# Four-layer graph network on one core: another way to spread the sorted rows of a tree feed-forward, f32 tables for the picks, and two row buffers moved

## The diff under test

In the tree's first block VectorE now writes, beside x, 16 words that hold 32 bf16 values: each weight as a sum of three bf16 parts, and the node of each level. The sorted block reads the rows in four DMAs, and works by quarters of the tokens: 4 bf16 matmuls turn the 32 values, 4 transposes turn x, and then for each level one bf16 matmul of 512 columns spreads the weight (a one-hot with three ones adds the parts) and one spreads the node. VectorE multiplies x by the first, ScalarE copies the second to `node`; the shifts on 2048 columns and the copies of the leaf are gone. In layer 3 `pick_tab`, `ij` and `hot` (the one-hot of the picks) become f32, while `iota16` stays bf16, and the buffers of SyncE's rows and indices move into slot 1 of the adjacency ring, which nothing else uses by then.

```diff
@@ -1144,6 +1144,10 @@
                 at = sb("fff_at", [P, NT, LEAVES], scope=s1)
                 leaf_sum = sb("leaf_sum", [P, LEAVES], scope=s1)
                 rank_f = sb("rank_f", [P, NT], scope=s1)
+                leaf_n = sb("leaf_n", [P, NT], scope=s1)
+                node_i = sb("node_i", [P, LEVELS, NT], I32, s1)
+                pw_rest = sb("pw_rest", [P, NT, LEVELS], scope=s1)
+                aux = rows[:, :, P:RW].bitcast(BF16)
                 x_mm, ssq_set, rooted, row_cp, scored, step, path_done, g_in, g_out, cnt_done, w_set, wn_turned, wn_cp, iota_set, rank_set, ones_set = (
                     sem(f"fff_{k}", s1) for k in ("x_mm", "ssq_set", "rooted", "row_cp", "scored", "step", "path_done", "g_in", "g_out",
                                                   "cnt_done", "w_set", "wn_turned", "wn_cp", "iota_set", "rank_set", "ones_set"))
@@ -1205,7 +1209,6 @@
                     link = Chain(dve, step)
                     dve.tensor_copy(tri_b[:, :], tri[:, :]).then_inc(ones_set, 1)
                     dve.tensor_copy(ones_b[:, :], ones[:, :]).then_inc(ones_set, 1)
-                    dve.memset(rows[:, :, P + LEVELS + 1:RW], 0.0)
                     dve.memset(on[:, :, 0:1], 1.0)
                     for q in range(4):
                         four = slice(4 * q, 4 * q + 4)
@@ -1232,7 +1235,12 @@
                     dve.wait_ge(iota_set, 2)
                     link(dve.tensor_copy(leaf_f[:, :], leaf_i[:, :]))
                     link(dve.tensor_tensor(at[:, :, :], leaf_hot, leaf_f[:, :].unsqueeze(1).broadcast_to([P, NT, LEAVES]), ALU.mult))
-                    link(dve.tensor_reduce(rows[:, :, P + LEVELS], at[:, :, :], AX, ALU.add))
+                    link(dve.tensor_reduce(leaf_n[:, :], at[:, :, :], AX, ALU.add))
+                    link(dve.tensor_copy(node_i[:, LEVELS - 1, :], leaf_n[:, :]))
+                    for l in range(LEVELS - 1):
+                        ins = dve.tensor_scalar(node_i[:, l, :], node_i[:, LEVELS - 1, :], LEVELS - 1 - l, None, ALU.logical_shift_right)
+                    link(ins)
+                    dve.tensor_copy(aux[:, :, 3 * LEVELS:4 * LEVELS], node_i[:, :, :].rearrange("p l t -> p t l"))
 
                     dve.wait_ge(cnt_done, 1)
                     link(dve.tensor_tensor_scan(leaf_sum[:, :], ones[:, :], bank[4][:, 0:LEAVES], 0.0, ALU.mult, ALU.add))
@@ -1245,7 +1253,11 @@
                     link(dve.tensor_tensor(at[:, :, :], at[:, :, :], leaf_hot, ALU.mult))
                     link(dve.tensor_reduce(rank_f[:, :], at[:, :, :], AX, ALU.add))
                     dve.wait_ge(g_out, 1)
-                    dve.tensor_copy(rows[:, :, P:P + LEVELS], pw[:, :, :])
+                    link(dve.tensor_copy(aux[:, :, 0:LEVELS], pw[:, :, :]))
+                    link(dve.tensor_tensor(pw_rest[:, :, :], pw[:, :, :], aux[:, :, 0:LEVELS], ALU.subtract))
+                    link(dve.tensor_copy(aux[:, :, LEVELS:2 * LEVELS], pw_rest[:, :, :]))
+                    link(dve.tensor_tensor(pw_rest[:, :, :], pw_rest[:, :, :], aux[:, :, LEVELS:2 * LEVELS], ALU.subtract))
+                    dve.tensor_copy(aux[:, :, 2 * LEVELS:3 * LEVELS], pw_rest[:, :, :])
                     dve.tensor_scalar(rank[:, :], rank_f[:, :], 1.0, None, ALU.subtract).then_inc(rank_set, 1)
 
                     for l in range(LEVELS):
@@ -1274,11 +1286,13 @@
                 srt = sb("srt", [P, NT, RW], scope=s2)
                 xsT = hT
 
-                leaf_b = ring[:, 0, :].bitcast(I32)
-                shifted = ring[:, 1:3, :].bitcast(I32)
-                auxT = ring[0:9, 3, :]
-                sel = sb("sel", [9, 9, P], scope=s2)
-                leaf_t = sb("leaf_t", [NT, LEVELS + 1], scope=s2)
+                AUX = 4 * LEVELS
+                ident_b = ring[:, 0, 0:P // 2].bitcast(BF16)
+                auxT = ring[0:AUX, 3, 0:N // 2].bitcast(BF16)
+                sel = sb("sel", [AUX, 2 * LEVELS, P], BF16, s2)
+                which = sb("which", [AUX, 2 * LEVELS], scope=s2)
+                leaf_t = sb("leaf_t", [NT, RW - P], scope=s2)
+                first_leaf = sb("first_leaf", [NT, 1], scope=s2)
                 reach_i = sb("reach_i", [NT, NP], I32, s2)
                 reach = sb("reach", [NT, NP], scope=s2)
                 skip0 = off_diag[0:NT, :]
@@ -1288,15 +1302,19 @@
                 add_n = sb("add_n", [1, NP], I32, s2)
                 t128 = sb("t128", [1, NP], scope=s2)
                 tmp = t128
-                rows_in, leaf_in, turned, aux_turned, cp, aux_cp, io_set, step, reach_set, tile_mm, spread, used_b, sh_set, sh_used, leaf_set = (
-                    sem(f"srt_{k}", s2) for k in ("rows_in", "leaf_in", "turned", "aux_turned", "cp", "aux_cp", "io_set", "step", "reach_set",
-                                                  "tile_mm", "spread", "used_b", "sh_set", "sh_used", "leaf_set"))
+                leaf_in, turned, aux_turned, cp, aux_cp, io_set, consts, step, reach_set, tile_mm, tile_read, spread, used_b, node_mm, node_cp = (
+                    sem(f"srt_{k}", s2) for k in ("leaf_in", "turned", "aux_turned", "cp", "aux_cp", "io_set", "consts", "step", "reach_set",
+                                                  "tile_mm", "tile_read", "spread", "used_b", "node_mm", "node_cp"))
+                rows_in = [sem(f"srt_rows_in{q}", s2) for q in range(4)]
 
                 @block.sync
                 def _(sp):
-                    sp.dma_start(leaf_t[:, :], t_sorted.rearrange("(t p) c -> t p c", p=P)[:, 0, P:P + LEVELS + 1]).then_inc(leaf_in, 16)
-                    sp.dma_start(srt[:, :, :], t_sorted.rearrange("(t p) c -> p t c", p=P)).then_inc(rows_in, 16)
-                    sp.wait_ge(rows_in, 16)
+                    tiles = t_sorted.rearrange("(t p) c -> p t c", p=P)
+                    sp.dma_start(leaf_t[:, :], t_sorted.rearrange("(t p) c -> t p c", p=P)[:, 0, P:RW]).then_inc(leaf_in, 16)
+                    for q in range(4):
+                        sp.dma_start(srt[:, 4 * q:4 * q + 4, :], tiles[:, 4 * q:4 * q + 4, :]).then_inc(rows_in[q], 16)
+                    for q in range(4):
+                        sp.wait_ge(rows_in[q], 16)
 
                 @block.gpsimd
                 def _(pool):
@@ -1309,71 +1327,80 @@
                         pool.iota(add_x[:, at], [[0, PAIRS[l]]], base=l * N, channel_multiplier=0).then_inc(io_set, 1)
                         pool.iota(add_n[:, at], [[0, PAIRS[l]]], base=2 ** l - 1, channel_multiplier=0).then_inc(io_set, 1)
 
+                def node_bank(g):
+                    return bank[7 if g % 2 == 0 else 3]
+
                 @block.tensor
                 def _(pe):
-                    pe.wait_ge(rows_in, 16)
-                    for i in range(NT):
-                        ins = pe.transpose(bank[i // 4][:, (i % 4) * P:(i % 4 + 1) * P], srt[:, i, 0:P], ident[:, :])
-                        if i % 4 == 3:
-                            ins.then_inc(turned, 1)
-                        ins = pe.transpose(bank[4 + i // 4][0:9, (i % 4) * P:(i % 4 + 1) * P], srt[:, i, P:P + 9], ident[:, :])
-                        if i % 4 == 3:
-                            ins.then_inc(aux_turned, 1)
                     pe.wait_ge(reach_set, 1)
-                    pe.wait_ge(cp, 1)
-                    pe.matmul(bank[0][:, 0:NP], skip0[:, :], reach[:, :], start=True, stop=True).then_inc(tile_mm, 1)
-                    pe.wait_ge(aux_cp, 4)
-                    pe.wait_ge(io_set, 4 * LEVELS + 1)
-                    for g in range(4 * 9):
-                        l = 8 if g < 4 else g // 4 - 1
-                        if g >= 4:
-                            pe.wait_ge(used_b, g - 3)
-                        pe.matmul(bank[4 + g % 4][:, :], sel[:, l, :], auxT[:, (g % 4) * CW:(g % 4 + 1) * CW],
-                                  start=True, stop=True).then_inc(spread, 1)
+                    pe.matmul(bank[3][:, 0:NP], skip0[:, :], reach[:, :], start=True, stop=True).then_inc(tile_mm, 1)
+                    pe.wait_ge(consts, 3)
+                    for q in range(4):
+                        pe.wait_ge(rows_in[q], 16)
+                        if q >= 1:
+                            pe.wait_ge(aux_cp, q)
+                        for i in range(4):
+                            ins = pe.matmul(bank[2][0:AUX, i * P:(i + 1) * P], srt[:, 4 * q + i, P:RW].bitcast(BF16), ident_b[:, :],
+                                            start=True, stop=True)
+                        ins.then_inc(aux_turned, 1)
+                        if q >= 2:
+                            pe.wait_ge(cp, q - 1)
+                        for i in range(4):
+                            ins = pe.transpose(bank[q % 2][:, i * P:(i + 1) * P], srt[:, 4 * q + i, 0:P], ident[:, :])
+                        ins.then_inc(turned, 1)
+                        pe.wait_ge(aux_cp, q + 1)
+                        for l in range(LEVELS):
+                            g = q * LEVELS + l
+                            if g >= 3:
```

(69 more changed lines are left out.)

## What the kernel has to compute

```python
def _L1_ffn_ref(x, w1s, b1s, w2s, b2s):
    current = zeros(T)                       # T = 2048, DEPTH = 7
    for _ in range(DEPTH + 1):
        all_nodes.append(current)
        score = einsum('td,td->t', flat_x, w1s[current]) + b1s[current]
        all_logits.append(score)
        current = current * 2 + (sign(score) + 1) / 2 + 1
    path_weights = gelu(abs(stack(all_logits, axis=1)))
    for i in range(DEPTH + 1):
        t_i = einsum('td,tdo->to', flat_x, w2s[all_nodes[i]]) + b2s[all_nodes[i]]
        out = out + t_i * path_weights[:, i][:, None]

def _L3_ffn_ref(x, Wq_pk, pk_keys, Wq, keys_table, values_table, Wo):
    # 8 heads, 128 keys in each of 2 halves, 16 + 16 kept, then the best 16 of the 256 sums
    scores, idx = top_k(sim, 16)
    index = idx[0][..., :, None] + 128 * idx[1][..., None, :]
    final_scores, pk_idx = top_k(scores[0][..., :, None] + scores[1][..., None, :], 16)
    ind = take_along_axis(index, pk_idx) + head * 128 ** 2
    k = einsum('bnhk,bnhkd->bnhd', softmax(final_scores), keys_table[ind])
    v = einsum('bnhk,bnhkd->bnhd', softmax(final_scores), values_table[ind])
    # causal attention of q = x @ Wq on k and v, then @ Wo
```

## Baseline

| | before |
|---|---|
| time, median of 3 | 3845.18 us |
| profiled execution, its own time | 3843.56 us |
| span of the profile | 3842.0 us |
| TensorE matmul busy | 3037.2 us (79%) |
| TensorE weight load busy | 2306.3 us (60%) |
| VectorE busy | 1958.4 us (51%) |
| ScalarE busy | 1448.0 us (38%) |
| GpSimd busy | 2058.3 us (54%) |
| GpSimd's indirect DMAs of layer 3, L1768 | 2024, 951 ns each |

### Its profile

One profiled execution on the slowest core, in us unless ns is written; L12 is line 12 of the kernel. 1 busy time (PEld: TensorE's weight loads), 2 busy tenths in 40 slices (PEclk: granted clock), 3 DMA queues, 4 the chain that ended last, 5 costly groups with the idle time before them and its releaser, 6 DMA issues. The chain is left out here.

```text
span 3842.0 us, 62933 instructions
## 1 busy us (share of the span) xinstructions
PE 3037.2 (79%) x16470; PEld 2306.3 (60%) x16471; DVE 1958.4 (51%) x7499; ACT 1448.0 (38%) x4400; POOL 2058.3 (54%) x2244
## 2 busy tenths in 40 slices
PE   8799668487799777877877887887787787788777
PEld 3343344246355476676666676666677666667666
DVE  6756413567133565455545555546545545554553
ACT  0266212110143344444444444444444444444443
POOL 0000011213100777777777777777777777777774
PEclk9999788669899888889988988988988889998889
DMA  4221025026532433333333333333333333333332
GB/s 147 98 87 45 18 82 187 25 77 186 175 100 88 141 104 107 108 106 108 107 107 108 107 107 107 109 106 108 108 108 106 107 107 108 107 107 107 107 107 72
DMA packets 206888, 403.99 MB, mean 105 GB/s; under 512 B 49851, under 2 KB 102083, under 8 KB 203972
## 3 DMA queue, kind: packets, MB, share of 16 engines
q0 software_dynamic: 102272, 276.05, 25.1%
q1 hardware_dynamic: 83524, 114.49, 9.2%
q10 hardware_dynamic: 20736, 9.45, 0.9%
HBM read 392.84 MB, written 6.95 MB: 104 GB/s over the span
## 5 line engine op out<-in xcount | busy, mean ns | idle before, releaser
L1768 POOL DMA_INDIRECT table_rows<-in_tables,row_i x2024 | 1924.0, 951 | 668.4 <-issue 611.1
L2180 PE MATMUL psum<-pick_diag,table_rows 128*128 128x128 f32 x4048 | 822.5, 287 | 6.6 <-DMA table_rows<-in_tables,row_i 6.6
L2182 PE MATMUL psum<-table_rows,pick_diag 128*128 128x128 f32 x4048 | 817.9, 285 | 0.0
L2180 PEld LDWEIGHTS psum<-pick_diag,table_rows 128*128 128x128 f32 x4048 | 655.4, 204 | 7.8 <-DMA table_rows<-in_tables,row_i 7.7
L2182 PEld LDWEIGHTS psum<-table_rows,pick_diag 128*128 128x128 f32 x4048 | 651.2, 203 | 0.0
L2251 ACT ACTIVATE pick_diag<-ident,w 128x128 f32<-128x128 f32 x2064 | 630.3, 390 | 0.7 <-PEq L1869 0.7
L2203 PE MATMUL psum<-ring,kv 128*128 128x128 f32 x2238 | 422.0, 367 | 218.7 <-ACT ring L2260 218.7
L2203 PEld LDWEIGHTS psum<-ring,kv 128*128 128x128 f32 x2238 | 392.0, 273 | 253.2 <-ACT ring L2260 253.2
L2310 DVE TENSOR_TENSOR r<-r 128x1 f32<-128x1 f32 x123 | 19.9, 161 | 855.0 <-PE psum L2206 855.0
L2165 PE MATMUL psum<-kv,ring 128*128 128x512 f32 (+3 forms) x648 | 279.6, 564 | 82.1 <-ACT kv L2245 69.6
L2198 PE MATMUL psum<-ident,ring 128*128 128x128 f32 x1119 | 170.1, 290 | 155.6 <-ACT ring L2260 153.9
(11 more groups left out here) (528 smaller groups left out, 4529.5 us busy)
## 6 DMA issues: line engine op xcount, KB each, us to landing
ring<-in_adjT SPq DMA_DIRECT2D x80, 1024.0 KB, 5.2
late_rows<-in_tables SPq DMA_DIRECT2D x3072, 1.0 KB
table_rows<-in_tables,row_i POOLq DMA_INDIRECT x2024
ring<-in_fff_w ACTq DMA_DIRECT2D x144, 64.0 KB, 2.3
ring<-in_fff_w SPq DMA_DIRECT2D x144, 64.0 KB, 2.3
ring<-in_fff_w POOLq DMA_DIRECT2D x96, 64.0 KB, 2.7
ew<-in_moe_w SPq DMA_DIRECT2D x8, 514.0 KB, 3.9
l_ew<-in_l_ew SPq DMA_DIRECT2D x1, 1536.0 KB
```

Source lines behind the costliest of these rows:

```text
L1768: pool.indirect_dma_start(rows[:, t % SLOTS, k, :], None, io["tables"], bass.IndirectOffsetOnAxis(ap=row_i[:, t % (2 * SLOTS), k:k + 1], a ...
L2180: pe.matmul(bank[4][:, 2 * KEYS:2 * KEYS + P], row[:, 0:P], diag[:, c % 2, k, :], start=(k == 0), stop=(k == TOP - 1))
L2182: ins = pe.matmul(bank[4][:, 2 * KEYS + P:2 * KEYS + 2 * P], diag[:, c % 2, k, :], row[:, P:2 * P], start=False, stop=(k == TOP - 1), skip ...
```

## Measured

Change in run time: -0.46%.

The changed kernel takes 3825.77 us (median of 7 runs, 3824.41 to 3831.91); the kernel before, run beside it, 3846.4 us. The ratio is 0.9954, with a 95% interval of 0.9942 to 0.9966: about 18 us less, where 27 us less was forecast. The ratio is taken over all runs; the two medians lie 20.6 us apart.

A forecast was written before the change was run, and what follows sets the result against it. TensorE was taken to pace the sorted block, and GpSimd's successive fetches layer 3. The terms summed as 3845.2 - 31 + 2.4 + 2 = 3818.6 us; the prediction was 3818 us, range 3810 to 3827.

The forecast's parts named there:

- The sorted block: Sorted block: TensorE at half clock, 0.43 us a bf16 matmul, two per level; block ends near 793 us, 31 us less.
- The first quarter: Start of the sorted block: first quarter there by 755.5 us, as the smaller transfer lands sooner.
- Turning a quarter: Sorted block: turning the four quarters adds about 2.3 us each, 9 us.
- More small VectorE work before the scatter: Tree's first block: some 12 small VectorE operations ahead of the scatter, 0.2 us each, 2.4 us more.
- Layer 3: Layer 3's 128 steps: VectorE about 0.35 us longer each, off the path behind GpSimd's successive fetches; 2 us more.
- the few waits: Layer 3: GpSimd waited for VectorE's indices only 9 times, 50.4 us; there the chain grows 2 us.
- The moved buffers: SyncE's row and index buffers, moved into the adjacency ring: cost nothing.
- The strongest way to slower: Layer 3: VectorE's 0.35 us comes onto the path every step, 45 us, giving 3861 us; slower given 0.03.

## Review

### Why the prediction was right in direction and wrong in size

The forecast was 27 us less, and about 18 us less (0.9954, 0.9942 to 0.9966) was measured. The main cause of the gain is the new sorted block; the main cause of the shortfall is that the f32 tables of layer 3 lengthen GpSimd's fetches, by 11.1 us in all, for which the forecast had nothing.

1. **The sorted block: right in total, and in part by luck.** Forecast: TensorE sets the pace, 0.43 us for a bf16 matmul of 512 columns at half clock, two for each level and quarter, 31 us less. In the traces the block went from 73.5 to 42.1 us, 31.4 us less, with a multiply every 0.85 us instead of 1.71 us and the granted clock at 0.50. Two smaller parts missed and cancelled. The first quarter was to begin 4.4 us after the rows' DMA, set by the smaller transfer; it began 6.6 us after (749.16 to 755.73), because TensorE waited for VectorE's `reach`, that for GpSimd's iotas, and an f32 matmul on `reach` came first. Turning a quarter was to take 2.3 us and took 1.6 to 1.7 us. (As written, the forecast's terms end the block at 792 us and not at 793.) With the whole change but bf16 tables the kernel took 3806.07 us, 0.9908 of the kernel before (0.9891 to 0.9925), which is 29 to 42 us less; its trace is 29.4 us shorter than that of the kernel before (3842.0 to 3812.6 us).

2. **More small VectorE work before the scatter: right.** Forecast 2.4 us; the stage grew from 58.3 to 60.5 us, 2.2 us.

3. **Layer 3: this step failed.** The forecast put VectorE's longer multiply off the path, because GpSimd's fetches follow one another and seldom wait for an index, and gave it 2 us at the few waits. Its size for VectorE was near: 0.35 us a step was forecast, and busy time rose by 38.1 us, 0.30 us a step (1950.7 us with bf16 tables, 1988.8 us with f32 ones, the rest of the kernel the same). The waits did grow by just 3.0 us (50.4 to 53.4). But the fetches run back to back, so whatever lengthens a fetch lengthens the kernel, and the prediction in effect took a fetch's 0.95 us as its own and fixed. It is not: a fetch that begins while VectorE is in a two-input SBUF operation (from 0.07 us behind its start to 0.145 us ahead of its end: 108 of 108 fetches in the changed kernel) is held until that ends, and finishes 0.818 us later. Of 53 fetches that began in the f32 reduction, as long but with one input, none was. The f32 multiply takes 0.69 us where the bf16 one took 0.43 us; fetches held behind it went from 29 to 65, and the time lost there from 3.8 to 15.9 us. The stage from first to last fetch grew by 13.2 us (2547.0 to 2560.2), 11.1 us of it in the fetches. By the times, f32 instead of bf16 tables cost 0.9954 - 0.9908, 18 us.

4. **The moved buffers: right, at no cost.** With them in the ring and bf16 tables the stage from first to last fetch took 2546.4 us, against 2547.0 us.

5. **The strongest way to slower** was that VectorE's 0.35 us a step would come onto the path in every step, 45 us. That rival had the right stage and the wrong mechanism: 0.69 us a step of further VectorE time in a reduction, with one input, left the kernel at 0.9959 of the kernel before, against 0.9954 without; the same time in a second multiply, with two inputs, raised it to 0.9985.

The f32 tables and the moved buffers, put into the kernel before without the new sorted block, made it slower: 1.0041 (1.0022 to 1.0059).

A hint stood in the trace of the kernel before. When the rows are scattered in the tree's first block, VectorE is in eight two-input operations, and three of GpSimd's sixteen indirect DMAs stretch (start, us):

```profile
725.45 4.89 DVE L1252 TENSOR_TENSOR fff_score<-on_path,fff_pw 128x16 f32<-128x16 bf16 x8
725.83 1.12 POOL L1261 DMA_INDIRECT t_sorted<-fff_rows,rank  x1 [49.66 <-DVE rank L1249]
727.25 1.74 POOL L1261 DMA_INDIRECT t_sorted<-fff_rows,rank  x1 [0.30 <-issue]
729.30 1.88 POOL L1261 DMA_INDIRECT t_sorted<-fff_rows,rank  x1 [0.30 <-issue]
731.48 0.95 POOL L1261 DMA_INDIRECT t_sorted<-fff_rows,rank  x1 [0.30 <-issue]
```

The third ends 0.83 us behind the last of the eight. From 731.48 us on they take 0.95 or 0.96 us again.

What stays open: how much a fetch is held depends on where VectorE's operation falls against the fetch's start. The part behind the compares and the pairs' sum moved between 5.2 us (changed kernel) and 10.7 us (f32 tables with the old sorted block) with no change to these operations' lengths, and with one trace of each kernel it isn't shown whether that goes with the kernel or with the execution. A table held in PSUM, which would leave the multiply one SBUF input, wasn't tried; operations of that form held none of the 22 fetches that began in them.

### What to carry to other kernels

Where GpSimd's indirect DMAs run back to back and pace a loop, it is not enough to ask whether VectorE is on the path; ask also whether its operation has two tensors in SBUF. Making such an operation longer (here bf16 to f32, 0.43 to 0.69 us) cost 13 us over 128 steps, while 0.69 us a step more of a reduction, which has one input, added 2.3 us to the stage and nothing clear of noise to the time. Two inputs are not the only case: a long cast of VectorE held GpSimd's iotas in the sorted block. Before a duration is taken as fixed, look at its longest instances, not its mean (951 ns, but up to 1252), and at what the other engines did then.

### What the runs showed of the hardware

- A fetch held behind a two-input SBUF operation of VectorE ends 0.818 us after that operation (mean; 0.814 to 0.824 us over the 115 held in the changed kernel), where an undisturbed fetch takes 0.947 us. So what it needs, it needs about 0.13 us after its start, an estimate from these two. Both f32 and bf16 operations hold it.
- The order of the starts decides. Fetches that began 0.07 us or more behind the multiply's start were held, 65 of 65; six that began within 4 ns of it were not.
- Reductions, and operations with one tensor in PSUM and one in SBUF, held none: 53 and 22 fetches began in them in the changed kernel, the longest 949 ns.
- Between two two-input operations that follow at once, the waiting fetch gets through: where the multiply ran twice, all 54 fetches that began well inside the first were released at its end.
- A cast of VectorE from SBUF to SBUF (f32 to bf16, 2048 elements in 32 partitions, 1.22 us) stretched four of GpSimd's iotas beside it to 0.95 to 1.17 us from 0.14 to 0.19 us, in each of the four traces with the new sorted block.
- A bf16 tensor_tensor of 512 elements with both inputs in SBUF took 0.43 us and the f32 one 0.69 us; a compare of 256 elements took 0.42 us with `ij` and `hot` in bf16 and with both in f32.
